# Shifting rows by one token with constant matrices on TensorE instead of through a transpose and a shifted copy

**Profile.** The page is one execution under the profiler, slowest core; times in us unless marked ns, Lnnn a source line. Parts: engine busy times, 40 slices in busy tenths (PEclk is TensorE's granted clock), DMA queues, the critical chain, the costliest instruction groups (busy, mean ns, idle before and its releaser), DMA issues.

```text
span 2862.6 us, 45645 instructions
## 1 busy us (share of the span) xinstructions
PE 1927.7 (67%) x17041; PEld 1085.9 (38%) x17041; DVE 1616.5 (56%) x2680; ACT 1419.5 (50%) x1942; POOL 693.0 (24%) x836
## 2 busy tenths in 40 slices
PE   5546685767758586775857677575867768575645
PEld 2232343433433343433443344433434334332424
DVE  6354646656475655657476564757456564664232
ACT  3425463655546463564636555464635556463322
POOL 0100413222131312304131221314123141413130
PEclk7868797898979898898979989798988989798776
DMA  3000000000000000000000000000000000000000
GB/s 104 4 0 1 1 2 4 1 5 1 5 1 1 5 2 4 1 4 3 2 4 1 5 1 4 1 1 5 2 4 1 5 1 1 1 1 4 1 1 4
DMA packets 20860, 14.49 MB, mean 5 GB/s; under 512 B 6820, under 2 KB 19470, under 8 KB 20622
## 3 DMA queue, kind: packets, MB, share of 16 engines
q1 hardware_dynamic: 20621, 11.32, 1.4%
HBM read 9.21 MB, written 2.10 MB: 4 GB/s over the span
## 4 chain that ended last, share of the span: by engine, by line
PE 33%; issue 26%; DVE 17%; ACT 9%; POOL 8%; POOLq 4%; DVEq 3%; ACTq 1%; DMA 0%; SPq 0%
PE ring L1045 7%; DVE neg_max L900 5%; PE pv_bank L1125 5%; ACT bbig L568 4%; POOL lrn L525 4%; ACT fbig L568 3%; PE ring L1112 3%; PE ring L1303 3%; PE ring L1101 3%; POOLq L534 2%; PE ring L1217 2%; PE ring L1260 2%; PE ring L1291 2%; POOL rstd L469 2%; DVE lneg L985 2%
## 5 line engine op out<-in xcount | busy, mean ns | idle before, releaser
L568 ACT ACTIVATE fbig<-ring 128x1024 f32<-128x1024 f32 (+5 forms) x696 | 727.6, 1064 | 478.4 <-PE ring L1045 232.9
L900 DVE TENSOR_REDUCE neg_max<-ring 128x2 f32<-128x1024 f32 x512 | 609.1, 1220 | 359.4 <-PE ring L1091 186.5
L568 ACT ACTIVATE bbig<-ring 128x1024 f32<-128x1024 f32 x256 | 256.3, 1027 | 404.0 <-PE ring L1045 292.0
L1045 PE MATMUL ring<-ident,bbig 128*128 128x128 f32 x1353 | 235.3, 327 | 188.7 <-DVE bbig L974 145.5
L1101 PE MATMUL ring<-fbig 51*128 51x512 bf16 (+1 forms) x1024 | 212.4, 425 | 180.2 <-ACT bbig L568 99.5
L525 POOL TENSOR_TENSOR lrn<-lss,neg_half 128x16 f32<-128x16 f32 x64 | 229.8, 3590 | 334.1 <-DVE lss L965 331.5
L1125 PE MATMUL pv_bank<-fbig,v_aug 128*32 128x512 f32 x2048 | 279.7, 618 | 40.6 <-ACT fbig L568 40.5
L1045 PEld LDWEIGHTS ring<-ident,bbig 128*128 128x128 f32 x1353 | 185.9, 168 | 238.9 <-issue 116.6
L1112 PE MATMUL ring<-fbig 51*128 51x512 bf16 (+1 forms) x1024 | 203.4, 397 | 81.7 <-ACT fbig L568 46.0
L469 POOL TENSOR_TENSOR rstd<-mv,neg_half 128x4 f32<-128x4 f32 x48 | 54.7, 1140 | 578.9 <-DVE mv L785 578.9
L1101 PEld LDWEIGHTS ring<-fbig 51*128 51x128 bf16 (+1 forms) x1024 | 50.8, 96 | 369.8 <-ACT bbig L568 128.6
(11 more groups left out here) (148 smaller groups left out, 3256.2 us busy)
## 6 DMA issues: line engine op xcount, KB each, us to landing
x_next<-in_x SPq DMA_DIRECT2D x8, 256.0 KB, 2.8
out<-res SPq DMA_DIRECT2D x8, 256.0 KB, 3.0
wl_qkv<-in_wl_qkv SPq DMA_DIRECT2D x1, 1536.0 KB
w<-in_w SPq DMA_DIRECT2D x1, 682.0 KB
rot_c<-in_rot_c SPq DMA_DIRECT2D x2, 256.0 KB
rot_s<-in_rot_s SPq DMA_DIRECT2D x2, 256.0 KB
wl_o<-in_wl_o SPq DMA_DIRECT2D x2, 256.0 KB
part<-in_alibi_b SPq DMA_DIRECT2D x1, 256.0 KB, 5.0
```

What stands on the lines that cost most here:

```text
L568: return nc.scalar.activation(dst, src, func, **k)
L900: release(V.tensor_reduce(neg_max[:, g, t, 2 * pr:2 * pr + 2], take(a, "s1", *i)[:].rearrange("p (m s) -> p m s", m=2), op=ALU.max, axis=A ...
L1045: return nc.tensor.transpose(dst, src, idt[0:k, 0:k])
```

**Timings so far.**

| | before |
|---|---|
| median of three runs | 2863.13 us |
| profiled execution, its own time | 2864.34 us |
| its span | 2862.6 us |
| granted TensorE clock, mean | 0.854 |
| TensorE matmul busy | 1927.7 us (67%) |
| VectorE busy | 1616.5 us (56%) |
| ScalarE busy | 1419.5 us (50%) |
| GpSimd busy | 693.0 us (24%) |

**Reference program.**

```python
def shift_token(t):
    t1, t2 = jnp.split(t, 2, axis=-1)
    t2 = jnp.pad(t2, ((0, 0), (1, 0), (0, 0)))[:, :-1]
    return jnp.concatenate([t1, t2], axis=-1)

def _layer(x, wqkv, qs, ksc, wo, lg, lb, w1, b1, w2, b2):
    h = shift_token(x)
    ...                      # local attention of h gives o
    x = x + o @ wo
    h = shift_token(x)       # the shift that is changed
    mu = h.mean(-1, keepdims=True)
    var = h.var(-1, keepdims=True)
    h = (h - mu) / jnp.sqrt(var + 1e-05) * lg + lb
    h = h @ w1 + b1
    a, g = jnp.split(h, 2, axis=-1)
    return x + (a * jax.nn.gelu(g, approximate=False)) @ w2 + b2
```

**Change tried.** The upper 64 channels of `yb` are shifted by matrix products with two constant matrices that hold ones next to the diagonal: `next_row[:, 0]` moves each token of a tile to the next row, and `next_row[:, 1]` brings the last token of the tile before to row 0. The step `x2T` is gone from all engines. VectorE copies the lower 64 channels directly from `yb`, and the upper 64 from PSUM. A pass then has a number of ring fillings that three does not divide, so the releases of each slot are counted separately, and each segment begins at slot 0. Otherwise the order is the one before.

```diff
-        3, 1, 1, 1, 2, 1, 4, 1, 5, 2, 3, 1, 3, 2, 2, 2, 2, 2, 4, 1, 1, 2, 1, 1, 2, 2, 3, 1, 9, 1, 1, 1, 3, 1, 1, 2,
+        3, 1, 1, 1, 2, 1, 4, 1, 5, 2, 3, 1, 3, 2, 2, 1, 2, 2, 4, 1, 1, 2, 1, 1, 2, 2, 3, 1, 9, 1, 1, 1, 3, 1, 1, 2,
...
-        3, 1, 2, 1, 1, 1, 4, 2, 3, 1, 2, 2, 1, 4]
+        3, 1, 2, 1, 5, 2, 3, 1, 2, 2, 1, 4]
...
-    steps += [(("l", l, "x2T"), 2, True), (("l", l, "hB"), 3, True), (("l", l, "norm"), 2, False), (("l", l, "hT"), 3, True)]
+    steps += [(("l", l, "hB"), 3, True), (("l", l, "norm"), 2, False), (("l", l, "hT"), 3, True)]
...
+        self.per = [len(range(k, self.n, 3)) for k in range(3)]
...
     def slot(self, name):
-        return self.index[name] % 3
+        return self.place[name] % 3
...
-        return [(slot, turn * (self.n // 3) + count) for slot, count in need.items()]
+        return [(slot, turn * self.per[slot] + self.before[slot] + count) for slot, count in need.items()]
...
-                yield (*L, "x2T")
-                release(shifted(take(*L, "x2T")), *L, "x2T")
-                act.drain().then_inc(xTb_ready, 1)
...
+            V.memset(next_row[:], 0.0)
...
+            V.tensor_copy(next_row[:, 0, 1:P], ident[:, 0:P - 1])
+            V.tensor_copy(next_row[:, 1, 0:1], ident[:, P - 1:P])
...
                 yield (*L, "hB")
-                release(V.tensor_copy(hn, take(*L, "hB")[:, 0:S].rearrange("p (t d) -> p t d", t=T)), *L, "hB")
+                dve.drain()
+                V.tensor_copy(hn[:, :, 0:64], yb[:, :, 0:64])
+                release(V.tensor_copy(hn[:, :, 64:128], take(*L, "hB")[:, 0:T * 64].rearrange("p (t d) -> p t d", t=T)), *L, "hB")
...
-                yield (*L, "x2T")
-                o = claim(*L, "x2T", after=[(*L, "wo", i) for i in range(2)])
+                yield (*L, "hB")
+                o = claim(*L, "hB", after=[(*L, "wo", i) for i in range(2)])
                 for t in range(T):
-                    last = transpose(o[:, t * P:(t + 1) * P], yb[:, t, :])
-                fill(last)
-                yield (*L, "hB")
-                o = claim(*L, "hB")
-                pe.wait_ge(xTb_ready, n * 4 + 2 + 2 * l)
-                for t in range(T):
-                    last = transpose(o[:, t * P:(t + 1) * P], xTb[:, t * P:(t + 1) * P])
+                    part = o[:, t * 64:(t + 1) * 64]
+                    last = mm(part, next_row[:, 0, :], yb[:, t, 64:128], start=True, stop=t == 0)
+                    if t:
+                        last = mm(part, next_row[:, 1, :], yb[:, t - 1, 64:128], start=False, stop=True)
                 fill(last)
```

More of the change, by code:

```diff
@@ L128, in __init__, with after @@
         assert len(set(items)) == len(items)
-        self.index = {name: before + i for i, name in enumerate(items)}
+        self.place = {name: i for i, name in enumerate(items)}
         self.n = len(items)
+        self.per = [len(range(k, self.n, 3)) for k in range(3)]
+        self.before = before
+    def after(self, turns):
+        return [count + turns * n for count, n in zip(self.before, self.per + [self.n])]
     def slot(self, name):
-        return self.index[name] % 3
+        return self.place[name] % 3
     def filled(self, name, turn):
-        return turn * self.n + self.index[name] + 1
+        return turn * self.n + self.before[3] + self.place[name] + 1
     def needs(self, turn, names, claim=None):
-        need = {} if claim is None else {self.slot(claim): self.index[claim] // 3}
+        need = {} if claim is None else {self.slot(claim): self.place[claim] // 3}
         for name in names:
-            need[self.slot(name)] = max(need.get(self.slot(name), 0), self.index[name] // 3 + 1)
-        return [(slot, turn * (self.n // 3) + count) for slot, count in need.items()]
+            need[self.slot(name)] = max(need.get(self.slot(name), 0), self.place[name] // 3 + 1)
+        return [(slot, turn * self.per[slot] + self.before[slot] + count) for slot, count in need.items()]
 def run_steps(segment, *streams):
@@ L188, in build @@
         pv_bank = [ctx.enter_context(nc.psum_tensor(f"pv_bank{i}", [P, 512], F32)) for i in range(2)]
-        PREP = 1
         FRONT, BACK = front_steps(), back_steps()
         WEIGHTS = weight_steps()
[L194 to L198, removed]
+        FIRST = Segment(interleaved(FRONT, WEIGHTS, [26, 1, 4, 1, 6, 1, 12, 1, 2, 1, len(FRONT) - 50]), [1, 0, 0, 1])
+        BOTH = Segment(interleaved(FRONT, BACK, RUNS), FIRST.after(1))
+        LAST = Segment(interleaved([], BACK, [0, len(BACK)]), BOTH.after(seqs - 1))
         assert BOTH.order.index(("l", 0, "xT")) < BOTH.order.index((0, "proj"))
@@ L204, in build @@
         identb = sb("identb", [P, P], BF16)
+        next_row = sb("next_row", [P, 2, P])
         shift_id = sb("shift_id", [P, P], BF16)
@@ L1256, in head @@
                     o = claim(*L, kind, t)
-                    pe.wait_ge(xTb_ready, n * 4 + 2 * l + 1)
+                    pe.wait_ge(xTb_ready, n * 2 + l + 1)
                     if kind == "qk":
```

**Outcome.** Slower: a run takes 1.3% more time than it did.

The changed kernel takes 2902.03 us (median of four runs, 2892.91 to 2903.75), against 2862.51 us for the kernel before on the same chip. The ratio is 1.0129, with a 95% interval of 1.0106 to 1.0152: it is slower by 39.5 us between the medians, and by 37 us between the means of all runs, which the ratio compares.

The account below looks back on a forecast made before the run. No engine was taken as full; what counted was how late the local layer's rows reach VectorE and the next exponential starts. Savings of 4.8 and 17.5 us, less 0.3 us of preparation, gave 22 us: 2841 us, range 2829 to 2857.

Parts of the forecast that it names:

- The price of the products: At the local layer's shift, seven half-width products take about 0.8 us on TensorE, estimated from the four transposes they replace.
- The saving in the last segment: In the last, unpaired stretch, addition to copy falls from 3.8 to 1.4 us: about 2.4 us a layer, together 4.8 us.
- The saving in a pass: In the loop, layer 0 takes 1.2 us less and layer 1's norm starts 1.3 us earlier: 17.5 us over seven passes.
- Preparing the matrices: Making the constant matrices for the shift adds some 0.3 us.
- The restart of the loop hides the first claim of a pass: The first claim of a pass waits for the previous pass's last eviction; the loop's restart was expected to hide it.
- The clock: TensorE's granted mean falls from 0.87 to 0.85 with less dense work: 5.6 us more a pass, 2880 us; slower: 0.06.

**Why the prediction was wrong.**

The prediction was 2841 us, 22 us faster; the kernel became 39.5 us slower. **The main cause is TensorE's granted clock.** In the last 121 us of a pass of the loop the changed kernel gets a mean of 0.88 and then 0.84 of full speed, where the kernel before got 0.94 and 0.95. Matmuls that the edit left alone run more slowly there, and the stretch takes 6.8 us more: 337.9 us a pass and not 331.1 us. With twelve idle products a pass, which nothing reads, put into two lulls of TensorE, the changed kernel took 2866.65 us, and its ratio to the kernel before fell from 1.0129 to 1.0014. The same twelve products in the kernel before gave 0.9990. So some 30 of the 37 us that the ratio makes of the loss come back in one kernel and not in the other, with the clock: 1.00 of full speed, not 0.84, in the pass's last stretch.

Point by point:

- *The price of the products (too small).* The prediction put the seven half-width products at 0.8 us, a size taken from four transposes. They took 1.78 us at full clock, against 0.67 us for the transposes. In the trace a product is two matmuls with two weight loads, and a transpose is one of each: 14 matmuls, one every 0.112 us, against four, one every 0.109 us. Half the columns saved nothing, and the count was put at seven. With the products alone put into the kernel before, the way to the norm's statistics became 0.71 and 0.85 us longer in the two layers.
- *The saving in the last segment (right in kind, too large).* 2.4 us a layer was forecast, and 1.40 us was measured (3.85 to 2.45 us from the addition to the statistics).
- *The saving in a pass (right in kind, too large).* 1.2 and 1.3 us were forecast; 0.46 and 0.32 us were measured. In the first pass the exponential behind layer 1's addition did start 1.26 us earlier, as forecast, but the products come between the scores behind it, and the norm came only 0.32 us sooner. The sum at the changed place is 8.3 us, and not 22 us.
- *Preparing the matrices (too small).* 0.3 us was forecast; the memset and the two copies keep VectorE busy for 0.94 us. No run shows what of it reaches the end.
- *A pass at an equal clock.* In the changed kernel with only the first four of the idle products, a pass that was granted the clock of before in all its stretches took 330.6 us, against 331.0 us. That is 0.4 us of the 0.78 us saved at the changed place; whether the four products cost the rest was not isolated.
- *The restart of the loop hides the first claim of a pass (right).* The forecast was that slots counted one by one cost a wait at the start of a pass and that the restart covers it. In the changed kernel TensorE's first transposes of a pass wait 0.88 us for the last slot; before, TensorE stood idle for 1.78 us there without waiting for anything the profile shows. With the twelve idle products it is 1.77 us, again without such a wait.
- *The clock (the step that failed).* The sum took every row at the clock it had before, and the clock stood as a side case with a fall from 0.87 to 0.85 and, with every other way to end slower, a chance of 6%. It fell from 0.88 to 0.86 in a pass like the ones shown, and from 0.854 to 0.836 over the whole. The smaller saving alone would have left 2855 us, inside the range; the clock turned it into a loss. In the trace's clock records one such pass has 95.6 us at 1.2 GHz, where before it had 78.2 us. The size of that fall was about right; its reason, less dense work, was not. TensorE's trace has 96 more matmuls, the lulls of TensorE during layer 1's norm are as long as before (1.12 and 0.81 us), and with the removed transposes put back the kernel still took 2894.32 us.

The Trainium skill, page "TensorE: Matmul & The Clock Gate", section "Terms", puts the penalty of throttled time at that time multiplied by one minus the granted share. An estimate by it is half of the 17.4 us more at 1.2 GHz, 8.7 us a pass; the traces show passes 6.8 us longer and 0.8 us of local saving swallowed, 7.6 us, which agrees in size. The section "HAM oscillation — how this bites in real kernels" of the same page says that a kernel whose groups of matmuls are parted by waits can lose the clock anew in each round. The trace agrees that the loss comes back: a stretch at 1.2 GHz begins 314.4 or 314.5 us after the store in each of five passes. The waits that this section of the Trainium skill describes are for DMA transfers; here the lulls end with another engine's result and are 1.12 and 0.81 us long.

What stays open is why the clock falls behind a lull in one kernel and not behind a lull of the same length in the other. The shift of one stretch by a microsecond or less goes with it, and every kernel in which the products replaced the second transposes came out slower than before, by 0.14% to 1.29%; but no run moved a stretch and left its work as it was. Nor is a lull of layer 1 always the place. With the products alone in the kernel before, the traced execution is at full clock behind the same lulls (the eight projection matmuls take 1.16 us) and has a stretch of 6.8 us at 1.2 GHz some 30 us earlier in the pass, which neither of the two kernels has there. Why the middle stretch also lost its clock (0.94 to 0.88), though its matmuls are the same but for four transposes less, was not isolated either; it came back in part with idle products that stand in another stretch.

**What to carry to other kernels.**

Where TensorE works in bursts with lulls between them, read the granted clock by stretch before summing durations: a saving of a few tenths of a microsecond in a pass can be outweighed by the clock that the new schedule is granted, in stretches that were not edited. When unchanged instructions take longer after an edit, fill the lulls with idle products in both kernels: here, what came back in one and not in the other was clock. And cost a product by the matmuls and weight loads that a trace records for one of its kind, not by the columns that it moves: a float32 product here has two of each, a float32 transpose one.

**What the runs showed of the hardware that was not expected.**

- More work made a kernel faster: twelve products a pass that nothing reads took the changed kernel from a ratio of 1.0129 to 1.0014, some 33 us, and 1.4 us off the kernel before, whose clock had not fallen.
- A loop settles into passes of nearly one length, with the granted clock falling at the same places: 331.1 us (five passes of before, within 0.2 us) and 337.9 us (five passes of after, within 0.2 us). With the transposes put back, passes alternated between 338.9 and 333.5 us.
- A float32 product stands in the trace as two matmuls and two weight loads, and at 64 columns each of its matmuls follows the last after 0.112 us, where a float32 transpose of 128 columns, one matmul, follows after 0.109 us. The seven products of sixteen layers are 224 matmuls. The tile's rows in after (duration in ns, least/median/most):

```profile
L1326 PE MATMUL ring<-yb,next_row x128: 222/275/323, 416.3 to 2873.3; 128*128 128x64 f32 x128
...
L1328 PE MATMUL ring<-yb,next_row x96: 275/275/275, 416.7 to 2873.5; 128*128 128x64 f32 x96
```
